# Two blocks of the last chunk's activations multiplied unsplit, in float32, with an unsplit W2

### What does this kernel compute?

```python
# per core: x [2048, 256], adj [2048, 2048], all float32
d = (adj.sum(-1) + 1e-5) ** -0.5
x = layernorm(x + (d[:, None] * adj * d[None, :]) @ (x @ W0) + bias)
agg = eps * x + adj @ x
h = agg @ W1 + b1                                  # [2048, 1024]
h = silu(h * rsqrt(mean(h * h, -1) + 1e-6) * rms_weight)
x = layernorm(x + h @ W2 + b2)                     # W2: [1024, 256]
```

### What was edited?

In chunk 3, blocks 0 and 1 are neither cast nor subtracted; their SiLU output `hid` is multiplied as plain float32 with a copy of W2 that was never split, one matmul in place of three. That copy is loaded into the place of an adjacency tile (tile 12) once the last adjacency unit has been split. The waits count the splits that are left, and GpSimd keeps blocks 3 and 5.

```diff
-POOL_S = (1, 3, 5)
+POOL_S = (3, 5)
+WHOLE = ((), (), (), (0, 1))
...
+        w2_whole = in_at("w2_whole", [P, HK, D], NT - TPC)
...
+        def split_blocks(c, h):
+            return sum(i not in WHOLE[j] for j in range(c + 1) for i in range(HK if j < c else h + 1))
...
+            wait_lo(sp, len(UNITS))
+            sp.dma_start(w2_whole[:, :, :], w2).then_inc(w2_whole_in, 16)
...
-                    if c != 2:
+                    if c != 2 and h not in WHOLE[c]:
                         act.wait_ge(act_ready, c * HK + h + 1)
                         act.copy(s_hi[c % 2][:, h, :], hid[c % 2][:, h, :]).then_inc(s_hi_ready, 1)
...
             def split_s(c, h):
-                pool.wait_ge(s_hi_ready, c * HK + h + 1)
+                pool.wait_ge(s_hi_ready, split_blocks(c, h))
...
             def split_s(c, *blocks):
                 for h in blocks:
+                    if h in WHOLE[c]:
+                        continue
...
                 for h in blocks:
+                    if h in WHOLE[c]:
+                        pe.wait_ge(act_ready, c * HK + h + 1)
+                        pe.wait_ge(w2_whole_in, 16)
+                        last = pe.matmul(out[:, 0:D], hid[c % 2][:, h, cols], w2_whole[:, h, :], start=(h == 0),
+                                         stop=(h == HK - 1))
+                        continue
                     if c < NJ - 1:
-                        pe.wait_ge(s_lo_ready, c * HK + h + 1)
+                        pe.wait_ge(s_lo_ready, split_blocks(c, h))
```

More of the change, by code:

```diff
@@ L158, in build @@
         w2_in = sem("w2_in")
+        w2_whole_in = sem("w2_whole_in")
         pool_consts = sem("pool_consts")
@@ L756, in split_s @@
                         continue
-                    dve.wait_ge(s_hi_ready, c * HK + h + 1)
+                    dve.wait_ge(s_hi_ready, split_blocks(c, h))
                     dve.tensor_tensor(s_lo[c % 2][:, h, :], hid[c % 2][:, h, :], s_hi[c % 2][:, h, :].bitcast(F32),
@@ L1116, in times_w2 @@
                     else:
-                        pe.wait_ge(s_lo_ready, c * HK + sum(i not in POOL_S for i in range(h + 1)))
+                        pe.wait_ge(s_lo_ready, split_blocks(c, h) - sum(i in POOL_S for i in range(h + 1)))
                     if c in WIDE:
```

### What did one profiled run look like?

How to read it: one execution, slowest core, us unless ns; L and a number is a source line. 1 busy time by engine, 2 the same in 40 slices (tenths; PEclk the granted TensorE clock), 3 DMA queues, 4 the chain that set the end, 5 groups by cost and what they waited for, 6 DMA issues and landing times.

```text
span 345.7 us, 4469 instructions; the slowest of 8 cores (342.2 to 345.7 us)
## 1 busy us (share of the span) xinstructions
PE 310.8 (90%) x1696; PEld 271.4 (79%) x1696; DVE 258.2 (75%) x352; ACT 170.7 (49%) x258; POOL 177.7 (51%) x153
## 2 busy tenths in 40 slices
PE   0968768977799999999999998999999999988994
PEld 0957668966799888788888786888887888877993
DVE  0699999999738999989572727961259642997596
ACT  3525333533333336635660974996049481870450
POOL 0025547453699755354289994128205173194163
PEclk9996987989699999999999999999999999995898
DMA  6999999640000000000800000000000100000103
GB/s 174 315 332 324 340 318 335 178 179 0 0 3 1 2 0 2 0 0 3 242 0 2 0 1 2 0 0 0 2 0 0 63 0 0 2 0 1 63 0 124
DMA packets 6965, 25.99 MB, mean 75 GB/s; under 512 B 1056, under 2 KB 2848, under 8 KB 4768
## 3 DMA queue, kind: packets, MB, share of 16 engines
q1 hardware_dynamic: 6944, 25.70, 23.2%
HBM read 23.60 MB, written 2.10 MB: 74 GB/s over the span
## 4 chain that ended last, share of the span: by engine, by line
DVE 41%; PE 33%; POOL 14%; ACT 4%; DMA 4%; issue 2%; SPq 1%; POOLq 0%; DVEq 0%
DVE deg_part L649 17%; PE bank L1061 9%; PE bank L1067 5%; POOL x L548 5%; POOL sq L535 4%; DVE ring_lo L251 4%; DMA at<-adj_t 4%; DVE hid L747 4%; DVE s_lo L758 3%; PE bank L1035 3%; POOL ring_lo L251 3%; DVE feat L660 2%; DVE s_hi L754 2%; PE bank L1038 2%; PE bank L1041 2%
## 5 line engine op out<-in xcount | busy, mean ns | idle before, releaser
L303 ACT CAST ring_hi<-at 128x1024 fp32r<-128x1024 f32 (+2 forms) x62 | 55.9, 910 | 57.4 <-PE bank L1067 33.8
L251 DVE TENSOR_TENSOR ring_lo<-at,ring_hi 128x1024 fp32r<-128x1024 f32 (+2 forms) x41 | 51.0, 1258 | 29.4 <-ACT ring_hi L303 29.2
L251 POOL TENSOR_TENSOR ring_lo<-at,ring_hi 128x1024 fp32r<-128x1024 f32 (+2 forms) x21 | 46.0, 2194 | 50.9 <-ACT ring_hi L303 50.9
L649 DVE TENSOR_REDUCE deg_part<-at 128x128 f32<-128x2048 f32 x16 | 60.0, 3783 | 1.1 <-DMA at<-adj_t 1.1
L1061 PE MATMUL bank<-ring_hi,feat 128*128 128x512 f32 x224 | 55.7, 390 | 0.0
L535 POOL TENSOR_TENSOR sq<-sq 128x512 f32<-128x512 f32 x28 | 37.6, 1344 | 31.9 <-ACT sq L358 26.5
L1061 PEld LDWEIGHTS bank<-ring_hi,feat 128*128 128x128 f32 x224 | 41.8, 188 | 8.6
L1125 PE MATMUL bank<-w2s,s_lo 128*128 128x256 f32 x128 | 37.3, 291 | 0.0
L365 ACT ACTIVATE hid<-hid,rms_sb 128x512 f32<-128x512 f32 x32 | 21.2, 714 | 26.5 <-DVE hid L747 26.5
L1038 PE MATMUL bank<-feat,ring_hi 128*128 128x512 f32 x116 | 33.0, 420 | 1.0 <-ACT ring_hi L303 1.0
L1067 PE MATMUL bank<-ring_lo,feat 128*128 128x512 f32 x112 | 30.3, 393 | 0.3 <-DVE ring_lo L251 0.2
(11 more groups left out here) (100 smaller groups left out, 601.2 us busy)
## 6 DMA issues: line engine op xcount, KB each, us to landing
at<-adj_t SPq DMA_DIRECT2D x16, 1024.0 KB, 31.4
xt_raw<-xt SPq DMA_DIRECT2D x4, 512.0 KB, 8.6
x<-x SPq DMA_DIRECT2D x4, 512.0 KB, 19.2
w_raw<-w SPq DMA_DIRECT2D x2, 1024.0 KB, 8.8
y<-x SPq DMA_DIRECT2D x6, 256.0 KB, 2.1
y<-x SPq DMA_DIRECT2D x4, 128.0 KB, 1.9
w_raw<-w SPq DMA_DIRECT2D x1, 256.0 KB, 3.6
bias_sb<-bias SPq DMA_DIRECT2D x1, 128.0 KB, 33.7
```

The lines of the kernel that those rows point to most:

```text
L251: eng.tensor_tensor(ring_out(unit_lo, unit), unit_source(unit), ring_out(unit_hi, unit).bitcast(F32), ALU.subtract).then_inc(done, 1)
L303: act.copy(ring_out(unit_hi, unit), unit_source(unit)).then_inc(hi_ready, 1)
L649: dve.tensor_reduce(deg_part[:, k, :], at[:, k, :, :].rearrange("p t n -> p n t"), axis=AX.X, op=ALU.add)\
```

### What were the times without the change?

| | |
|---|---|
| time, median of 3 runs | 348.38 us (347.29 to 348.57) |
| profiled execution, its own time | 347.44 us |
| its span, slowest core (5) | 345.7 us |
| spans of all cores | 342.2 to 345.7 us |
| PE busy | 310.8 us (90%), 1696 matmuls |
| DVE busy | 258.2 us (75%) |
| ACT busy | 170.7 us (49%) |
| POOL busy | 177.7 us (51%) |

### What was predicted before the run?

The prediction took gapless TensorE to bound the last 20 us: +0.7 us of float32 work, less 0.1 us that VectorE was behind, gave +0.6 us on 348.38 us, stated as 348.9 us; the range was 347.5 to 350.1 us.

### Faster or slower?

New time over old: 1.0064, so slower.

The changed kernel took 350.32 us (median of 8 runs, 349.20 to 351.95) against 347.94 us (median of 8, 347.29 to 348.90): ratio 1.0064, 95% interval 1.0042 to 1.0087, some 2.2 us slower (the two medians lie 2.4 us apart). Forecast were 348.9 us and a range that ended at 350.1.

What follows compares the result with a forecast made beforehand.

Steps and rivals of the forecast that it cites:

- TensorE has no gap in the last 20 us and sets the end: Chunks 2 and 3, from 323.07 us: TensorE is busy without a gap to 340.68 us, and the tail from there is fixed.
- VectorE gets ahead and then waits for it: Chunk 3: VectorE loses one subtraction (0.69 us), gets 0.7 us ahead, then waits for TensorE at the last tiles.
- A float32 product over 256 columns costs 0.45 us, three split ones 0.36: Chunk 3 on TensorE: eight float32 matmuls replace eight three-matmul groups, adding 8 x 0.09 = 0.7 us of work.
- If a float32 instruction cost no more than a split one (0.12 us): Strongest rival, chunk 3: eight products at 0.24 us each, TensorE done 1 us earlier, time 347.7 us; no separate chance given.
- The load of 1 MB costs nothing: The load of unsplit W2 falls some 50 us before its use; the sum gives it no term.
- The sum: +0.6 us: End of the kernel: +0.7 us of TensorE work, less the 0.1 us that VectorE was behind.

### Why the forecast of +0.6 us missed

**The main cause of the measured 0.64% is a lower granted clock of TensorE in that comparison, and not the length of the changed instructions.** In the comparison that measured 350.32 us, the changed kernel's profile has stretches of 5 to 15 us at a granted clock of 0.81, neither of the two usual levels (0.50, 1.2 GHz, and 1.00, 2.4 GHz), from 197 us on, and its runs had a mean clock of 0.935. In four further comparisons on four chips the same program had a mean clock of 0.958, no such stretch in any profile, and was 0.15 to 0.38% slower, 0.90 us over all runs. So, by these four, 0.9 of the 2.2 us belongs to the program at the usual clock; the remaining 1.3 us appeared only together with the stretches. On a core with an equally short half clock in both profiles, the piece from 185 to 310 us, with no changed instruction on TensorE, grew from 121.2 to 125.0 us. Slowest core against slowest core that piece grew by 3.4 us, but it began 1.7 us earlier, and the next one, up to the end of the RMS spread, was 1.4 us shorter, with less time at half clock. TensorE's last stage grew from 17.4 to 18.8 us: 0.4 us by the float32 products, 1.0 by the clock.

The Trainium skill, "TensorE: Matmul & The Clock Gate", section "Seeing it yourself", describes a peak-current limiter that takes a whole die to 13/16 of the clock (81.2%) when three or more cores of it run dense matmuls. The trace agrees in the level (0.81) and in that a die's four cores change together, within about 1.5 us. It doesn't agree in that the state lasts as long as the load: here it comes and goes within a TensorE load that is dense throughout, and in the profiled executions of the same program on four other occasions, eight cores dense, it never came.

Why the stretches fell on the changed kernel there is open. The kernel before took 347.94 us in that comparison against a median of 347.09 in the four others, so it may have been touched too, and less. It wasn't traced beside the changed one there.

Step by step:

- *TensorE has no gap in the last 20 us and sets the end; VectorE gets ahead and then waits for it.* Right. After the change VectorE starts the last add 0.19 us after going idle, and with all eight blocks unsplit it waited 4.37 us in one place, while the kernel took 349.24 us, 0.60% more than before.
- *A float32 product over 256 columns costs 0.45 us, three split ones 0.36.* Right in kind, a little large: eight of them took 3.27 us, 0.41 each, so +0.4 us for all eight and not +0.7. With 32 of them, the two instructions of each started 0.216 us apart, 0.43 us a product, and TensorE's last stage grew by 2.0 us. The Trainium skill, "FP8 and Floating Point Precision", section "TensorE Precision Notes", counts four passes for true float32. The trace agrees roughly: a float32 product, two instructions of about 0.21 us each, took 3.4 to 3.6 times as long as a split one over the same 256 columns, which takes 0.12 us.
- *If a float32 instruction cost no more than a split one (0.12 us), the kernel would be 0.7 us faster.* Refuted by the same 0.21 us.
- *The load of 1 MB costs nothing.* Right: added alone to the kernel before it gave ratio 1.0004 (0.9989 to 1.0019).
- *The sum: +0.6 us, all of it in TensorE's last stage.* This is the step that failed. It took the clock, in that stage and ahead of it, and the time around the spans as unchanged. At the usual clock the recorded spans did about what it says: the longest grew by 0.44 us, on average over four chips. But the time outside the longest span grew by 0.46 us (1.82 to 2.28), which no row of one core shows, and in the comparison that was forecast the clock did the rest, 1.3 us. (348.38 us and 0.6 make 349.0 us and not 348.9; that slip decides nothing.) The range ended 1.7 us above the time before, and the measured time was 0.2 us past it. The program's own +0.9 us lies inside that range.

Not settled: what the 0.46 us outside the spans is, which came with the unsplit products (without the 1 MB load it was +0.53 us, with the load alone +0.03), and whether the stretches at 0.81 depend on the program at all.

### What carries over to other kernels?

On an engine without gaps, price a replacement by the distance of starts at the same number of columns: an unsplit float32 product cost 0.41 to 0.43 us against 0.36 for three split ones, so it could only pay where the splits, not TensorE, are on the path; no run here is such a case. Relief given to engines that then wait is worth nothing, as 4.37 us of VectorE's idle time showed. Before a difference of some tenths of a per cent is explained by the code, compare the granted clock ahead of the first changed instruction, and measure on a second chip: here one program read 0.64% and 0.15% slower.

### What did the runs show of the hardware?

- A third clock level of 0.81, in stretches of 5 to 15 us, on a whole die together. Split groups of three products that start every 0.36 us at a clock of 1.00 started every 0.40 us in it, 11% more; matmuls over 512 columns went from 0.23 to 0.26 us, 16% more (core 5, the last W1 product). The clock is 19% lower.
- How much of such a loss reaches the end depends on the half clock behind it. On core 5 the last instruction of the last W1 product came 3.4 us later than before (311.0 against 307.6 us), but the last one of the spread was no later (322.3 against 323.0 us). Before, the clock was at 0.50 for 10.2 us in between; in the changed kernel it stayed at 0.81 there. On core 4, at 0.50 for 3.4 us in both, the spread came 2.8 us later, with TensorE's waits for VectorE's splits down from 3.1 to 2.2 us.
- Which core is slowest is set by that half clock, which begins on every core of the kernel before at 311 to 313 us, where TensorE waits for VectorE's splits. Core 5 (345.7 us) and core 4 (342.2 us) ran the same code. The windows of core 5:

```profile
311.00:317.00 6.00, 4.43 (x20) 3.92 (x20) 5.18 (x13) 0.00 (x0) 2.99 (x5) 0.64 0.00 1
317.00:323.00 6.00, 6.00 (x31) 6.00 (x30) 1.45 (x5) 0.00 (x0) 1.59 (x2) 0.51 0.25 90
311.00:323.00 12.00, 10.43 (x48) 9.92 (x49) 6.64 (x18) 0.00 (x0) 4.58 (x6) 0.57 0.13 46
```

and of core 4:

```profile
311.00:323.00 12.00, 10.13 (x73) 9.90 (x74) 8.91 (x23) 2.23 (x4) 4.03 (x6) 0.86 0.13 46
```

Core 5 got 48 matmuls done in these 12 us, core 4 73. The half clock lasted 3.4 us on four cores of that profile and 10.2 us on the other four; other profiles also have cores with 6.8 us, or with none. In each of the nine profiles without stretches at 0.81 the slowest core is one with 10.2 us.
